# Where alpha is clipped, and in which buffer it lies, in a fused wavelet, Mamba-style and quantised FFN kernel

## The edit

Before, `decay` made tanh in `tdt`, then two affine passes with a relu between them into a second buffer `alpha`, which clip at 0.99. After, tanh and one affine pass (0.5 t + 0.5) both work in place in one buffer per group (`dtb[g % 2]`), and the clip to 0.01 and 0.99 is one `tensor_scalar` on VectorE, between the step that forms the scan's input and the scans. That step reads alpha - 1 in place of t - 1; the factor of 0.5 that this brings was in the B gate's constant, which becomes 0.5 as the C gate's is. The semaphores `t_ready` and `b_formed` go, and with them the step's wait for t alone: it now waits for alpha. The waits of ScalarE for `b_formed` and `state_out` before it writes the two buffers go too.

```diff
-        tdt, alpha = tile(4), tile(5)
+        dtb = [tile(4), tile(5)]
...
             def soft_plus(g, m):
                 act.wait_ge(u_ready, MT * g + m + 1)
-                if g >= 1:
-                    act.wait_ge(b_formed, MT * (g - 1) + m + 1)
-                t = tdt[:, m * GRP:(m + 1) * GRP]
+                t = dtb[g % 2][:, m * GRP:(m + 1) * GRP]
...
-                A(v, v, ACT.Identity, scale=gate_half, bias=gate_half).then_inc(gate_ready, 1)
+                A(v, v, ACT.Identity, scale=0.5, bias=gate_half).then_inc(gate_ready, 1)
...
             def decay(g, m, n):
                 act.wait_ge(dt_done, MT * g + m + n)
-                if g >= 1:
-                    act.wait_ge(state_out, MT * (g - 1) + m + n)
-                c = slice(m * GRP, (m + n) * GRP)
-                A(tdt[:, c], tdt[:, c], ACT.Tanh, scale=0.05).then_inc(t_ready, n)
-                act.wait_ge(t_ready, MT * g + m + n)
-                link(A(alpha[:, c], tdt[:, c], ACT.Relu, scale=-1.0, bias=c98))
-                A(alpha[:, c], alpha[:, c], ACT.Identity, scale=-0.5, bias=c99).then_inc(alpha_ready, n)
+                t = dtb[g % 2][:, m * GRP:(m + n) * GRP]
+                link(A(t, t, ACT.Tanh, scale=0.05))
+                A(t, t, ACT.Identity, scale=0.5, bias=gate_half).then_inc(alpha_ready, n)
...
-                step(V.memset(gate_half[0:64], 0.25))
-                step(V.memset(gate_half[64:], 0.5))
-                step(V.memset(c98, 0.98))
-                step(V.memset(c99, 0.99))
+                step(V.memset(gate_half, 0.5))
...
             def recur(g, m0, k):
-                xc, st = xcv[g % 2], rec[g % 2]
+                xc, alpha, st = xcv[g % 2], dtb[g % 2], rec[g % 2]
...
-                dve.wait_ge(t_ready, MT * g + m0 + k)
-                V.scalar_tensor_tensor(st[:, c], tdt[:, c], 1.0, st[:, c], SUB, MUL).then_inc(b_formed, k)
-                dve.wait_ge(b_formed, MT * g + m0 + k)
                 dve.wait_ge(alpha_ready, MT * g + m0 + k)
+                link(V.scalar_tensor_tensor(st[:, c], alpha[:, c], 1.0, st[:, c], SUB, MUL))
+                link(V.tensor_scalar(alpha[:, c], alpha[:, c], 0.01, 0.99, MAX, MIN))
                 for i in range(2 * m0, 2 * (m0 + k)):
                     ci = slice(i * SIDE, (i + 1) * SIDE)
                     a = step(V.tensor_tensor_scan(st[:, ci], alpha[:, ci], st[:, ci], 0.0, MUL, ADD))
```

More of the change, by code:

```diff
@@ L134, in build @@
         gate_half = cut(1)
-        c98 = cut(1)
-        c99 = cut(1)
         def tile(n, cols=2048):
@@ L143, in build @@
         silz = [tile(3), silz_odd[:, :]]
-        tdt, alpha = tile(4), tile(5)
+        dtb = [tile(4), tile(5)]
         rec = [tile(6), tile(7)]
-        wx_raw = tdt
-        wdt_raw = alpha
+        wx_raw = dtb[0]
+        wdt_raw = dtb[1]
         hid = arena[:, 0:HT * NTOK]
@@ L230, in build @@
         state_out = sem("state_out")
-        t_ready = sem("t_ready")
-        b_formed = sem("b_formed")
         alpha_ready = sem("alpha_ready")
```

## What the kernel has to compute

```python
x_conv = silu(causal_conv4(x_proj))
x_ssm  = x_conv @ W_x.T                  # B (16), C (16), dt_in (512)
dt     = softplus(dt_in @ W_dt.T + b_dt)
alpha  = sigmoid(dt * 0.1)
B_gate = sigmoid(mean(B)); C_gate = sigmoid(mean(C))
gated  = (1.0 - alpha) * B_gate * x_conv
alpha_c = clip(alpha, 0.01, 0.99)
h      = scan(h = alpha_c * h + gated)   # along 256 tokens
y      = (h * C_gate + D * x_conv) * silu(z)
out    = y @ W_out.T
```

## Where the time went without the edit

| what | value |
|---|---|
| median of 3 runs | 267.02 us (266.03 to 267.39) |
| the profiled execution's own time, its span | 267.66 us, 265.5 us |
| TensorE matmuls busy | 224.9 us (85%) |
| VectorE busy | 234.0 us (88%) |
| ScalarE busy | 153.0 us (58%) |
| GpSimd busy | 50.9 us (19%) |
| chain that ended last, VectorE / TensorE / ScalarE | 47% / 34% / 6% |
| L778 on ScalarE, 9 times | 9.5 us, mean 1.054 us |
| L779 on ScalarE, 9 times | 9.5 us, mean 1.054 us |
| L1130 scans on VectorE, 32 times | 19.9 us, mean 0.676 us |
| granted TensorE clock, 85 to 205 us | 1.00 |

### One profiled run, no edit

How to read it: one execution, slowest core, us unless ns; L and a number is a source line. 1 busy time by engine, 2 the same in 40 slices (tenths; PEclk the granted TensorE clock), 3 DMA queues, 4 the chain that set the end, 5 groups by cost and what they waited for, 6 DMA issues and landing times.

```text
span 265.5 us, 2466 instructions
## 1 busy us (share of the span) xinstructions
PE 224.9 (85%) x756; PEld 119.9 (45%) x756; DVE 234.0 (88%) x476; ACT 153.0 (58%) x162; POOL 50.9 (19%) x49
## 2 busy tenths in 40 slices
PE   0267985999999999899999989999999659915975
PEld 0123442544444454244444434458888624203663
DVE  4899998679999999898969499999969978998995
ACT  1140135365575996479631999999000449977940
POOL 1000030000250110771140000000120200007992
PEclk9999996799999999999999999999999779985898
DMA  6999100000300010100100101100000000000233
GB/s 222 332 370 373 39 0 2 0 0 0 80 0 0 1 42 0 40 0 0 40 1 0 40 2 40 40 0 0 2 1 0 0 1 2 0 0 1 79 118 121
DMA packets 7069, 13.22 MB, mean 50 GB/s; under 512 B 944, under 2 KB 2960, under 8 KB 7056
## 3 DMA queue, kind: packets, MB, share of 16 engines
q1 hardware_dynamic: 6640, 12.85, 15.1%
q10 hardware_dynamic: 416, 0.21, 0.3%
HBM read 8.86 MB, written 2.10 MB: 41 GB/s over the span
## 4 chain that ended last, share of the span: by engine, by line
DVE 47%; PE 34%; issue 7%; ACT 6%; DMA 3%; POOL 1%; SPq 0%; DVEq 0%; ACTq 0%; POOLq 0%
PE ps L487 12%; PE ps L477 12%; DVE arena L1091 7%; PE ps L505 7%; DVE small L1285 6%; DVE small L1050 3%; DMA img<-in_x 3%; DVE wave L1308 2%; DVE img L1300 2%; DVE arena L989 2%; ACT xnT L721 1%; POOL small L354 1%; PE ps L464 1%; DVE arena L1130 1%; DVE lh L989 1%
## 5 line engine op out<-in xcount | busy, mean ns | idle before, releaser
L477 PE MATMUL ps<-xnT,winT 128*128 128x512 f32 x128 | 60.2, 620 | 4.5 <-ACT xnT L721 3.3
L487 PE MATMUL ps<-arena,fold 128*128 128x512 f32 x128 | 56.6, 594 | 0.9 <-ACT arena L757 0.9
L1091 DVE SCALAR_TENSOR_TENSOR arena<-ps,par,arena 128x510 f32<-128x510 f32 (+2 forms) x48 | 35.3, 745 | 9.0 <-ACT arena L730 7.9
L477 PEld LDWEIGHTS ps<-xnT,winT 128*128 128x128 f32 x128 | 24.9, 199 | 36.1 <-issue 31.6
L487 PEld LDWEIGHTS ps<-arena,fold 128*128 128x128 f32 x128 | 24.1, 190 | 30.9 <-issue 28.9
L354 POOL TENSOR_TENSOR small<-small 128x4 f32<-128x4 f32 x8 | 8.9, 1108 | 109.7 <-DVE small L1058 109.7
L505 PE MATMUL ps<-woutT,wave 128*128 128x256 f32 x128 | 28.0, 379 | 0.0
L505 PEld LDWEIGHTS ps<-woutT,wave 128*128 128x128 f32 x128 | 24.3, 190 | 4.2 <-issue 1.0
L365 POOL TENSOR_TENSOR arena<-arena,gates 128x512 f32<-128x512 f32 x10 | 13.1, 1336 | 54.6 <-DMA gates<-gate_row 33.6
L730 ACT ACTIVATE arena<-ps,par 128x512 f32<-128x512 f32 x16 | 12.3, 777 | 16.4 <-PE ps L477 16.4
L1130 DVE TENSOR_TENSOR_SCAN arena<-arena 128x256 f32<-128x256 f32 x32 | 19.9, 676 | 2.0 <-ACT arena L779 1.7
(11 more groups left out here) (138 smaller groups left out, 336.1 us busy)
## 6 DMA issues: line engine op xcount, KB each, us to landing
img<-in_x SPq DMA_DIRECT2D x4, 512.0 KB, 9.7
w_raw<-in_w_t SPq DMA_DIRECT2D x2, 1024.0 KB, 14.3
gates<-gate_row SPq DMA_DIRECT2D x16, 128.0 KB, 2.3
out<-img SPq DMA_DIRECT2D x7, 256.0 KB, 2.1
arena<-in_w_x SPq DMA_DIRECT2D x1, 1024.0 KB, 10.5
arena<-in_w_dt_t SPq DMA_DIRECT2D x1, 1024.0 KB, 12.5
winT<-in_w_in_t SPq DMA_DIRECT2D x1, 1024.0 KB, 14.9
arena<-in_wd SPq DMA_DIRECT2D x1, 576.0 KB, 8.4
```

Of the source, the lines that this page charges most:

```text
L477: last = nc.tensor.matmul(bank(X0 + m % 2 if part == 0 else DZ[m]), lhsT=winT[:, c:c + P], rhs=xnT[:, k * NTOK + g * GRP:k * NTOK + (g + 1 ...
L487: last = nc.tensor.matmul(out, lhsT=w[:, k * stride + at:k * stride + at + P], rhs=xcv[g % 2][:, k * GRP:(k + 1) * GRP], start=k == 0, sto ...
L1091: ins = V.scalar_tensor_tensor(dst[:, :, j:], src[:, :, 0:SIDE - j], w, dst[:, :, j:], MUL, ADD)
```

## Forecast, written ahead of the run

No engine binds alone: VectorE through the first group's recurrence, TensorE through two groups, VectorE from group 2's recurrence to the mixing. 1.8 + 3.1 - 0.4 = 4.5 us at most, taken as 4.2, gave 271.2 us (269.2 to 272.8).

## Timing with the edit

The edit cost 2.6% of the run time.

The changed kernel takes 273.42 us (median of six runs, 272.46 to 274.27), against 266.61 us for the kernel before (six runs): 1.0255 times as long, 95% interval 1.0217 to 1.0292. It is slower by 6.8 us. The profiled execution took 273.57 us with a span of 271.4 us, 5.9 us over the span before; the profiled execution before, at 267.66 us, lay a little above all the timed runs before, and that accounts for the difference between 5.9 and 6.8.

A forecast was written before the change was run, and what follows sets the result against it.

The forecast's parts named there:

- The price of a clip: VectorE's recurrence: 0.78 us per clip of 1,024 columns, 0.52 us per 512, gaps included; 1.8 us a group.
- Group 0 passes on whole: First group's recurrence: VectorE has no gap before the convolution TensorE waits for, so all 1.8 us reach TensorE.
- Group 1 is absorbed: Group 1's recurrence: clips cost nothing, as VectorE waits for taps behind TensorE and ScalarE is 2.3 us earlier.
- Groups 2 and 3, 3.1 us: VectorE behind group 1: scans 0.75 us later, last two tiles 1.05 us, group 3 1.8 us less a 0.51 us wait.
- TensorE's next tile waits for that first addition: Mixing: VectorE's first addition frees the PSUM bank for TensorE's fifth tile, only about 0.4 us ahead of need.
- 1.8 + 3.1 - 0.4 = 4.5 us at most: Sum to the mixing: group 0, plus the delay behind group 1, less the PSUM bank's margin; 4.2 us taken.
- The other side: Opposite case: clips at half price and ScalarE's 9 us of saved passes closing TensorE's waits, ending at 266.3 us.

## Looking back

### Why the prediction was wrong: the direction held, the size did not

The forecast was 271.2 us (range 269.2 to 272.8): 4.2 us on top of the 267.02 us known for the kernel before, whose median of six runs is 266.61. The measured time was 273.42 us, 6.8 us above that median, slower than forecast and outside the range.

**The main cause of the slower time** is the twelve clips that VectorE now makes in the recurrence. With the clips left out and all else of the change kept, the kernel took 266.56 us, 0.9987 of the time before (0.9956 to 1.0017); with them 273.42 us. They act in two ways: about 4.4 us as delay on VectorE, read between the first recurrence step and the first mixing addition (93.01 us before, 97.45 after), of which about 4.3 us reach TensorE, and about 1.5 us more because that delay makes TensorE wait 2.6 us in the mixing and its clock falls. With that wait filled by matmuls that add nothing, the clips all in place, the eighty matmuls behind it took 17.53 in place of 18.98 us; the time of the kernel went from 274.01 to 271.82 us with both run beside each other, and from 273.42 to 272.60 us in runs apart.

**The price of a clip** was put at 0.78 us for 1,024 columns and 0.52 us for 512, gap included, 1.8 us a group. It was 0.72 and 0.46 us, 1.64 us a group (512 of the 2,048 tokens; groups 0 to 3 are worked one after the other). This was a small overestimate, as the prediction itself allowed.

**Group 0 passes on whole.** Forecast 1.8 us, as VectorE has no gap until the convolution that TensorE waits for. Confirmed: the step after the recurrence moved from 107.78 to 109.22 us, while the recurrence itself began 0.21 us earlier, so 1.65 us; and TensorE, which waits for it, went on at 111.58 in place of 110.14 us. (Its wait grew by more, from 1.2 to 3.3 us, because it also got there 0.7 us sooner.) With clips in groups 2 and 3 alone the stretch to the first mixing addition was 1.67 us shorter than with all.

**Group 1 is absorbed.** Confirmed: with the clip in group 1 alone the kernel took 266.20 us, no more than with none. VectorE waits there for taps of the convolution that TensorE and ScalarE deliver, and these waits shrank by 0.9 us.

**Groups 2 and 3, 3.1 us.** The forecast had 0.75 us for the scans of group 2, 1.05 for its last tiles and 1.3 for group 3. The traces show 0.81 us for the first: scans at 153.33 in place of 151.08 us, and of those 2.25 us the 1.44 us by which TensorE and ScalarE came later are group 0's. By the measured prices the rest is 0.92 us, and 1.64 less the lost wait of 0.51 = 1.13 us. Together that is 2.9 us, and the whole delay to the first addition was 4.4 us, where the forecast's terms gave 4.9.

**TensorE's next tile waits for that first addition.** Confirmed, with a smaller margin: the forecast had the PSUM bank freed some 0.4 us ahead of need, so that the rest of the delay would come back to TensorE. TensorE restarted at 192.33 us, 0.47 us after the start of the addition that frees the bank. The kernel before began this tile without a gap at 188.27 us, and the same 0.47 us behind its addition at 187.63 make 188.10 us, so the margin was 0.17 us. TensorE was 4.1 us late, and 4.3 us counted from the recurrence's start. Up to this point the forecast of 4.2 us is about what the trace shows, with some luck: the delay of VectorE (4.9 us in the forecast, 4.4 in the trace) and the margin were both put too high, and the two errors partly cancel.

**The step that failed** is the end of the sum, "1.8 + 3.1 - 0.4 = 4.5 us at most". It took TensorE to go on at its old rate after the wait. The wait of 2.6 us was a consequence of the forecast's own terms, and no term asked what the clock would do. The granted clock fell from 1.00 to 0.50; VectorE could add the first tile behind the wait only at 195.80 us, where with the wait filled it was ready by 194.34 us, and from the first to the sixth addition it took 5.67 us (5.79 in a second trace) in place of 4.29; with the wait filled, 4.23. That is 1.4 to 1.6 us that the sum lacked. The Trainium skill, page "TensorE: Matmul & The Clock Gate", section "Part 1: The HAM clock gate", says that an idle TensorE is throttled to 1.2 GHz and a busy one runs at 2.4; the traces agree at this place, with the granted clock at 0.50 behind the wait and at 1.00 there once the wait was filled. Not every wait did this: the one of 3.1 us for the convolution in the changed kernel left the clock at 1.00.

**What is left.** The sixth addition comes at 197.53 in place of 191.92 us, 5.6 us later; counted from the recurrence's start it is 4.44 + 1.38 = 5.8 us, as the recurrence began 0.21 us earlier in that execution. Behind it the two traces differ by another 0.3 us, which is not a cost of the change that these runs can show, as the same stretch took 70.6 to 72.0 us in seven traces. That makes the 5.9 us between the spans. The medians lie 6.8 us apart because the profiled execution of the kernel before was 1.05 us above its median. So about 1 us of the measured loss is not placed: with the term for the clock the forecast would have been some 272.7 us, and with the wait filled the kernel still took 6.0 and 5.0 us more than the kernel before, where the first of its two traces has TensorE 4.3 us late.

**The other side,** that ScalarE's saved passes close waits of TensorE and end at 266.3 us, did not come. ScalarE did save 9.1 us of busy time, and TensorE's 0.9 us wait for silu went, but VectorE set the end of that stretch, so nothing was gained by it: TensorE only waited longer for VectorE.

### What to carry to other kernels

Moving work from an engine with slack to a full one is priced stretch by stretch: the same clip was free in one group, cost its full length in another, and could be placed by asking where the full engine had waits. A new wait of TensorE can cost twice, once by its length and once by the matmuls behind it at half clock, and where the wait can't be removed, matmuls that add nothing can keep the clock up. An engine that is hardly on the chain (ScalarE here, 6% before) gave nothing back for the 9 us it was spared.

### What the runs showed of the hardware

The length of a wait alone did not tell whether the clock would fall. In the changed kernel TensorE waited twice: 3.1 us for the convolution, with the granted clock at 1.00 before, in and after it, and 2.6 us in the mixing, after which it was 0.50. The timeline of TensorE and the windows of the kernel after, around the first wait:

```profile
104.87 3.60 PE L483 MATMUL ps<-arena,fold 128*128 128x512 f32 x8
111.58 1.98 PE L473 MATMUL ps<-xnT,winT 128*128 128x512 f32 x4 [3.11 <-DVE arena L1078]
```

```profile
108.00:110.00 2.00, 0.47 (x2) 0.00 (x0) 1.93 (x4) 1.48 (x2) 0.56 (x1) 1.00 0.00 0
110.00:112.00 2.00, 0.42 (x1) 0.30 (x2) 1.97 (x3) 0.49 (x1) 2.00 (x3) 1.00 0.57 131
112.00:114.00 2.00, 1.76 (x5) 0.58 (x4) 1.68 (x3) 0.40 (x1) 2.00 (x2) 1.00 0.00 0
```

The fall behind the wait in the mixing came in all three traces in which it stood unfilled (2.58 us in each). The wait for the convolution left the clock at 1.00 in three traces with a clip in group 0 (3.11, 3.13 and 3.04 us), but in a fourth, the second one with the filled wait, it was 2.56 us long and the clock fell to 0.50. In the kernel before, sixteen matmuls of a transpose took 1.91 us, and the next sixteen, behind a wait of 2.08 us, 3.60 us, with a mean clock of 0.70 from 208 to 212 us. So waits of 2.1 to 3.1 us lowered the clock in some of these traces and left it in others; what decides was not tried. In the changed kernel TensorE had idled another 0.43 us up to 185.65 us, some 4 us ahead of the wait in the mixing, but it did so with the wait filled too, at a clock of 1.00.

Matmuls with weights of zero were enough to hold the clock at 1.00 in the mixing, in both traces with that wait filled.
